# A new instruction order on all engines in a fused attention and mixture-of-experts layer

## The edit

The work is the same, except that the normalisation of the second norm (`xn2`) moves from VectorE to ScalarE; the selects keep their 1024 and 512 elements. The order changes on four engines:

- TensorE: users of one `ps_w` bank stand further apart; `xn2_T` moves from the last slot of a step to the first slot of the next; `xn_T` and `qkv` work one block further ahead.
- ScalarE: in a slot the PSUM evictions stand ahead of the exponential, the other copies behind it.
- VectorE: the first norm is done five blocks ahead (before: four), the rotary products move from the end of a step to its slot 3, and the row maxima are spread anew between the norm's steps.
- GpSimd: the copy of v and the sum of the rotary products move up.

The steps start one earlier, and more of them stand outside the loop (seven iterations of three steps, before eight). The diff, cut to its core:

```diff
--- before
+++ after
-            def norms(n, has, between):
-
+            def norm_parts(n, has):
                 tile = lambda b: lambda t: x_sb[:, bass.ds(b * T + t * D, D)]
-                parts = [(0, n + 4, tile(n + 4), xn), (1, n - 2, lambda t: at[:, t], at),
-                         (2, n - 3, tile(n - 3), xn2)]
-                parts = [p for p in parts if has(p[1])]
-                if not parts:
...
-                    else:
-                        dve.wait_ge(at_ready if q == 1 else x1_ready, b + 1)
-                        settle(dve, dve_passed)
-                    for t in range(TT):
-                        st.did(v.bn_stats(out=ln_st[:, q * TT + t], in_=src(t)))
-                    if q == parts[-1][0]:
-                        between(0)
-                between(1)
+                parts = [(0, n + 5, tile(n + 5)), (1, n - 2, lambda t: at[:, t]), (2, n - 3, tile(n - 3))]
+                return [p for p in parts if has(p[1])]
+
...
+            def norm_rsqrt(n, has, st, parts, between):
+
                 cs = slice(parts[0][0] * TT, parts[-1][0] * TT + TT)
                 if has(n + 4):
-                    wait(dve, xn_ready, n + 4)
-                rsqrt(nc, st, ln_mv[:, cs, 1], ln_y[:, cs], ln_h[:, cs], ln_t[:, cs],
-                      lambda k: between(k + 3))
-                if has(n + 4):
-                    xc = slice(0, TT)
-                    v.scalar_tensor_tensor(ln_b[:, xc], ln_mv[:, xc, 0], -1.0, ln_y[:, xc],
-                                           ALU.mult, ALU.mult).then_inc(xstat_ready, 1)
-                between(RSQRT_STEPS + 3)
+                    wait(dve, xn_ready, n + 5)
+                if has(n - 4):
+                    settle(dve, dve_passed)
+                    wait(dve, xn2_ready, n - 3)
+                rsqrt(nc, st, ln_mv[:, cs, 1], ln_y[:, cs], ln_h[:, cs], ln_t[:, cs], between)
+                v.scalar_tensor_tensor(ln_b[:, cs], ln_mv[:, cs, 0], -1.0, ln_y[:, cs],
+                                       ALU.mult, ALU.mult).then_inc(stats_ready, 1)
...
+            def add_residual(n, st):
+
+                st.wait()
+                row = x_sb[:, bass.ds((n - 2) * T, T)]
+                v.tensor_tensor(row, row, at[:].rearrange("p t d -> p (t d)"), ALU.add)\
+                    .then_inc(x1_ready, 1)
...
             def step(n, par, has):
                 nx = (par + 1) % RING
...
-
+                parts = norm_parts(n, has)
+                st = Steps(dve, norms_step, (n + 5) * NORMS)
                 if has(n + 1):
                     row_max(n + 1, 2)
-                norms(n, has, between)
-                if has(n + 4) and not has(n + 3):
+                for part in parts[:2]:
+                    norm_stats_of(n, st, part)
+                if has(n + 1):
+                    row_max(n + 1, 3)
+                for part in parts[2:]:
+                    norm_stats_of(n, st, part)
+                if has(n - 4):
+                    logits_out(n - 4)
+                if has(n + 1):
+                    row_max(n + 1, 4)
+                if has(n + 5) and not has(n + 4):
                     constants()
+                if has(n + 3):
+                    rotary(n + 3)
+                if has(n + 1):
+                    row_max(n + 1, 5)
+                    shift(n + 1, nx, 0)
+                if has(n - 1):
+                    divide(n - 1, 0)
+                if has(n + 1):
+                    row_max(n + 1, 6)
+                if parts:
+                    norm_aggregate(st, parts)
+
+                def between(k):
+
+                    if has(n + 1) and k in (1, 5, 9):
+                        row_max(n + 1, 7 + k // 4)
+                    if has(n - 1) and k == 5:
+                        divide(n - 1, 1)
+
+                if parts:
+                    norm_rsqrt(n, has, st, parts, between)
+                else:
+                    for k in range(RSQRT_STEPS):
+                        between(k)
+                if has(n + 1):
+                    row_max(n + 1, 10)
+                if parts:
+                    norm_residual(n, has, st)
+                if has(n + 1):
+                    row_max(n + 1, 11)
+                    shift(n + 1, nx, 1)
+                if has(n - 2):
+                    add_residual(n, st)
+                if has(n + 2):
+                    row_max(n + 2, 0)
+                if has(n - 1):
+                    attn_out(n - 1)
                 if has(n + 2):
                     row_max(n + 2, 1)
...
@@ -860,18 +862,17 @@
                     causal(n - 1, G - 1)
                 if has(n + 2):
                     low_parts(n + 2, (par + 2) % RING)
+                    keep_v(n + 2, (par + 2) % RING)
                 if has(n):
                     causal(n, 0)
-                if has(n + 2):
-                    keep_v(n + 2, (par + 2) % RING)
+                if has(n + 3):
+                    sum_rope(n + 3)
                 if has(n):
                     causal(n, 1)
                 if has(n - 4):
                     keep_xn2T(n - 4)
                 if has(n):
                     causal(n, 2)
-                if has(n + 3):
-                    sum_rope(n + 3)
...
+            def scale_xn2(b):
+
+                act.wait_ge(stats_ready, b + 9)
+                wait(act, xn2t_done, b + CREDIT)
+                for t in range(TT):
+                    c = 2 * TT + t
+                    last = s.activation(xn2[:, t], x_sb[:, bass.ds(b * T + t * D, D)], ACT.Identity,
+                                        bias=ln_b[:, c:c + 1], scale=ln_y[:, c:c + 1])
+                last.then_inc(xn2_ready, 1)
...
@@ -1024,42 +1035,44 @@
             def step(n, par, has):
                 i2 = (par + 2) % RING
                 for u in range(NU):
-                    if has(n):
-                        exps(n, u)
-                    if has(n - 4) and u == 0:
-                        evict_xn2T(n - 4)
                     if has(n - 1) and u == 0:
                         evict_oT(n - 1, 2)
-                    if has(n + 2) and u == 0:
-                        high_parts(n + 2, i2, 0)
                     if has(n) and u == 1:
                         evict_q(n, 1)
-                    if has(n + 2) and u == 1:
-                        high_parts(n + 2, i2, 1)
-                    if has(n + 3) and u == 2:
-                        scale_x(n + 3)
+                    if has(n - 4) and u == 1:
+                        evict_xn2T(n - 4)
                     if has(n - 1) and u == 3:
                         evict_oT(n - 1, 3)
-                    if has(n + 2) and u == 4:
+                    if has(n + 2) and u == 6:
                         evict_k(n + 2, i2, 0)
-                    if has(n + 2) and u == 5:
-                        evict_k(n + 2, i2, 1)
-                    if has(n + 2) and u == 6:
-                        evict_q_max(n + 2, 0)
                     if has(n) and u == 6:
                         evict_oT(n, 0)
-                    if has(n + 1) and u == 7:
+                    if has(n + 2) and u == 7:
+                        evict_k(n + 2, i2, 1)
+                    if has(n + 1) and u == 8:
                         evict_q(n + 1, 0)
-                    if has(n + 3) and u == 8:
-                        evict_xnT(n + 3)
-                    if has(n - 1) and u == 8:
+                    if has(n + 2) and u == 9:
+                        evict_q_max(n + 2, 0)
+                    if has(n - 1) and u == 9:
                         evict_otokT(n - 1)
                     if has(n) and u == 9:
                         evict_oT(n, 1)
-                    if has(n + 3) and u == 11:
+                    if has(n + 2) and u == 10:
+                        evict_q_max(n + 2, 1)
+                    if has(n + 4) and u == 11:
+                        evict_xnT(n + 4)
+                    if has(n):
+                        exps(n, u)
+                    if has(n + 2) and u == 0:
+                        high_parts(n + 2, i2, 0)
+                    if has(n + 2) and u == 1:
+                        high_parts(n + 2, i2, 1)
+                    if has(n + 4) and u == 2:
+                        scale_x(n + 4)
+                    if has(n + 3) and u == 4:
                         evict_v(n + 3)
-                    if has(n + 2) and u == 11:
-                        evict_q_max(n + 2, 1)
+                    if has(n - 3) and u == 10:
...
@@ -1123,9 +1136,11 @@
             def xn_T(b):
                 pe.wait_ge(xn_ready, b + 1)
-                wait(pe, qT_ready, 2 * b - 3)
-                if isinstance(b, int) and b == 1:
-                    pe.wait_ge(qtmax_ready, 1)
+                if isinstance(b, int) and b < 2:
+                    wait(pe, rope_parts, b)
+                    wait(pe, vraw_ready, b)
+                else:
+                    pe.wait_ge(qtmax_ready, 2 * b - 3)
                 for t in range(TT):
```

(140 more changed lines are left out.)

## The computation

```python
# x: [32, 256, 128]; 16 heads of 8; window of 128 keys; LN has no weights
h = LN(x)
q, k = rotary(h @ Wq.T), rotary(h @ Wk.T); v = h @ Wv.T
s = q @ k.T * 8**-0.5, masked where key > query or key < query - 127
x = x + LN(softmax(s) @ v @ Wo.T + bo)
t = LN(x)                                    # 8192 tokens
e = argmax(softmax(t @ router_w + router_b)) # 8 experts
rank = number of earlier tokens with the same e
y = rank < 160 ? relu(t @ w1[e] + b1[e]) @ w2[e] + b2[e]
               : relu(t @ ow1 + ob1) @ ow2 + ob2
out = x + LN(y)
```

## Where the time went without the edit

| | before |
|---|---|
| median of 3 launches (lowest to highest) | 1017.0 us (1016.92 to 1019.81) |
| the profiled launch, its own time | 1020.83 us |
| span of the profile | 1019.1 us |
| TensorE matmul busy | 814.6 us (80%) |
| VectorE busy | 755.6 us (74%) |
| ScalarE busy | 522.8 us (51%) |
| GpSimd busy | 443.8 us (44%) |
| mean granted TensorE clock | 0.904 of full speed |

### One profiled run, no edit

How to read it: one execution, slowest core, us unless ns; L and a number is a source line. 1 busy time by engine, 2 the same in 40 slices (tenths; PEclk the granted TensorE clock), 3 DMA queues, 4 the chain that set the end, 5 groups by cost and what they waited for, 6 DMA issues and landing times. The chain is left out here.

```text
span 1019.1 us, 20547 instructions
## 1 busy us (share of the span) xinstructions
PE 814.6 (80%) x5569; PEld 527.4 (52%) x5650; DVE 755.6 (74%) x2432; ACT 522.8 (51%) x1126; POOL 443.8 (44%) x580
## 2 busy tenths in 40 slices
PE   1788888888798888888888888888888669999280
PEld 0355555555555555555555555555555356677270
DVE  6677887777767777777777677777787558886582
ACT  1466655555555566556556555556555314432251
POOL 5254444444434444444444344444443215776514
PEclk9799997999979999889999799999999869999595
DMA  8122221111111111111111111111211082111110
GB/s 250 49 54 52 49 49 40 45 47 46 41 41 41 41 41 41 41 41 44 46 44 41 41 42 48 44 41 44 49 48 37 0 245 66 42 31 42 46 58 21
DMA packets 68485, 54.35 MB, mean 53 GB/s; under 512 B 12576, under 2 KB 63520, under 8 KB 68448
## 3 DMA queue, kind: packets, MB, share of 16 engines
q1 hardware_dynamic: 63456, 48.75, 18.5%
q10 hardware_dynamic: 1872, 3.80, 1.3%
q0 software_dynamic: 3120, 1.35, 0.7%
HBM read 11.24 MB, written 9.08 MB: 20 GB/s over the span
## 5 line engine op out<-in xcount | busy, mean ns | idle before, releaser
L1001 ACT ACTIVATE probs<-ps_s 128x512 f32<-128x512 f32 x384 | 229.5, 599 | 278.9 <-PE ps_s L1203 274.9
L463 DVE TENSOR_REDUCE neg_max<-ps_a 128x2 f32<-128x512 f32 (+1 forms) x384 | 262.9, 686 | 118.6 <-PE ps_a L1189 115.9
L846 POOL TENSOR_SCALAR_AFFINE_SELECT probs<-probs 128x1024 f32<-128x1024 f32 x128 | 140.6, 1098 | 257.1 <-ACT probs L1001 257.1
L1189 PE MATMUL ps_a<-k_diag,qT_max 128*128 128x512 f32 x384 | 244.6, 638 | 1.6 <-DVE neg_max L463 1.6
L1203 PE MATMUL ps_s<-q_diag,kT 128*128 128x512 f32 x384 | 210.3, 549 | 0.3 <-ACT probs L1001 0.2
L1188 PE MATMUL ps_a<-mask_sb,eye_b 128*128 128x512 bf16 x304 | 129.2, 425 | 2.5 <-DVE neg_max L463 2.5
L1145 PE MATMUL ps_w<-eye_r,aug 128*128 128x128 f32 x768 | 101.7, 261 | 33.3 <-ACT qT_max L980 23.6
L1145 PEld LDWEIGHTS ps_w<-eye_r,aug 128*128 128x128 f32 x768 | 90.3, 151 | 72.7 <-ACT qT_max L980 28.7
L1203 PEld LDWEIGHTS ps_s<-q_diag,kT 128*128 128x128 f32 x384 | 78.9, 206 | 25.8 <-issue 13.5
L820 POOL TENSOR_TENSOR rope<-rope_c,rope_s 128x512 f32<-128x512 f32 x32 | 40.7, 1272 | 113.8 <-DVE rope_s L449 113.8
L1189 PEld LDWEIGHTS ps_a<-k_diag,qT_max 128*128 128x128 f32 x384 | 86.6, 226 | 0.8 <-issue 0.7
(11 more groups left out here) (153 smaller groups left out, 1422.6 us busy)
## 6 DMA issues: line engine op xcount, KB each, us to landing
k_diag<-kT SPq DMA_DIRECT2D x256, 64.0 KB, 2.0
q_diag<-qT SPq DMA_DIRECT2D x256, 64.0 KB, 2.0
x_dram<-x_sb SPq DMA_DIRECT2D x1, 4096.0 KB, 16.9
out_x<-fin SPq DMA_DIRECT2D x16, 256.0 KB
w_sb<-in_w SPq DMA_DIRECT2D x8, 256.0 KB, 4.0
slot_tok<-lot_tok,lot_slot POOLq DMA_INDIRECT x64
probs<-in_masks SPq DMA_DIRECT2D x1, 512.0 KB, 10.9
ow_sb<-in_ow SPq DMA_DIRECT2D x2, 256.0 KB, 14.4
```

Source lines behind the costliest of these rows:

```text
L463: v.tensor_reduce(o, i, AX.X, ALU.max, negate=True).then_inc(max_done, 1)
L846: gp.affine_select(out=d, in_=d, compare_op=ALU.is_ge, fill=zero, base=0, pattern=[[0, HG], [0, 2], [1, P]], channel_multiplier=-1)
L1001: s.activation(o, i, ACT.Exp, scale=SM_SCALE).then_inc(exp_done, 1)
L1189: mm(bank, q, keys, start=False, stop=True).then_inc(sa_done, 1)
```

## Timing with the edit

The kernel now needs 11.0% less time.

| | before | after |
|---|---|---|
| median (lowest to highest), 4 launches each | 1018.4 us (1016.92 to 1024.5) | 907.1 us (906.48 to 908.13) |
| ratio, 95% interval | 1 | 0.8898 (0.8859 to 0.8937) |
| the profiled launch, its own time | 1020.83 us | 906.48 us |
| first and last score matmul (`ps_s`) starts | 50.4 and 796.1 us | 58.7 and 684.6 us |

What follows compares the result with a forecast made beforehand. TensorE was taken to set the attention stage's pace, closely followed by VectorE. About 3.0 of 5.8 us per step, 93 us over 31 steps, less about 1 us for one more lead-in step, gave 925 us (885 to 970).

Steps and rivals of the forecast that it cites:

- the wait for xn2: Attention stage: TensorE idles 2.0 us per step ahead of the transpose of xn2, waiting for VectorE; the change removes it.
- the half clock: Attention stage: about a fifth of a step (4.9 us) runs at half speed; full speed would do it in 2.4 us.
- 5.8 us of loss: TensorE's loss per attention step: 3.4 us idle plus 2.4 us half clock; about 3.0 us counted as gain.
- The waits for the PSUM banks: TensorE idles 0.9 us per step before aug transposes for a ps_w bank; bank users get one or two slots for evictions.
- One more lead-in step: Fill ahead of the attention steps: one more step there costs about 1 us.
- The new wait that was foreseen: Attention steps: three engines this close, coupled through banks only two deep, will not run without new waits; no separate size.
- 18.6: Attention step in us on TensorE alone: 24.4 less 3.4 idle and 2.4 half clock.
- The cut to about a half: Attention steps: only about 3.0 of the 5.8 us counted as gain, for a step of 21.4 us.
- the forecast 93: Gain in us over 31 attention steps, with a step at 21.4 us.
- The way to a slower kernel: Exponentials behind up to three evictions, bunched row maxima, half clock kept: about 1 us more a step, 1048 us; chance 0.04.

## Afterwards

### Why the prediction was right, and where it was not

The forecast was 925 us (885 to 970); the median is 907.1 us, for 1018.4 before. The main cause of the gain is that TensorE no longer stands idle for xn2 and no longer falls to half clock behind that gap: this part alone took 89 us off the old kernel.

**The main cause, as forecast.** The prediction put the wait for xn2 at 2.0 us per step and the half clock, whose stretches begin behind it, at 2.4 us, of 5.8 us of loss in all. Moving xn2 alone to ScalarE, with its transpose in the next step's first slot, took the old kernel from 1019.0 to 930.0 us: 89 us, for 111 with the whole change, with the wait at 0.0 and the granted clock at 1.00. Undone alone in the new kernel it cost 44 us (951.4 us), with the clock still at 1.00. So its worth depends on what else waits: in the new kernel the eviction order is worth nearly as much (42 us), and the evictions first without the xn2 part were not tried on the old kernel.

**The clock: right in cause; its size came back in full only with the other waits gone.** The prediction put the half clock at 2.4 us per step and counted it in full beside the idle time. With the gap filled by useless matmuls the granted clock rose from 0.91 to 1.00, and TensorE's busy time without them fell from 20.8 to 18.8 us per step. But the kernel took 992.0 us, only 27 us or 0.9 us per step less: idle time and filling together grew by 0.9 us per step, 0.6 of it a wait for ScalarE's eviction of `oT`, because TensorE got there sooner. In the changed kernel TensorE is busy 184.90 / 200 of 20.2 us, 18.7 us per step, and idle 1.5 us for 3.6: there both the 2.1 us of busy time and 2.1 us of idle time are gone from the step. The Trainium skill, TensorE: Matmul & The Clock Gate, section Terms, gives the penalty as throttled time times (1 - K/N), with K/N the share of clock pulses passed. By that rule, with a fifth of a step of 24.4 us at half clock, it would be an estimated 2.4 us. TensorE's busy time agrees roughly, with 2.0 and 2.1 us; the time of the kernel does not where only the clock is given back, with 0.9 us.

**The waits for the PSUM banks: right that they go, wrong about what takes them away.** The prediction credited the one or two slots that the bank users get for their evictions, and named exponentials behind evictions only as a danger. The eviction order is what does it. With xn2 moved and the evictions first, but TensorE's slots, VectorE's and GpSimd's order as before, the kernel took 872.3 us, 58 us less than with xn2 alone, and no wait for an eviction of `qT_max`, `qT` or `oT` was left. With the wide spacing and the exponentials first it took 948.7 us, 42 us more than the changed kernel, and 1.4 us per step of waiting for evictions was back. An exponential needs 0.6 us and has two banks; an eviction stuck behind it holds up TensorE itself.

**The rest of the new order costs time.** This the prediction did not see. Between 872.3 and 907.1 us lie the slots of TensorE, and with them the slots of ScalarE's evictions, the order of VectorE and GpSimd, the first norm five blocks ahead, and the loop with more steps outside it. Of those 35 us, 8.4 lie in the fill and 26 in the steps: the exponentials run from 50.8 to 651.1 us in the faster kernel and from 59.2 to 685.7 us in the changed one. Which of these differences makes up the 26 us was not tried separately, and so the cause stays open. The profile shows that the changed kernel waits 1.4 us per step for the division on VectorE, and the faster one not at all, and that VectorE is busy 17.9 us per step in the one and 17.2 us in the other, for the same work. Moving that division up by itself gave back only 8.5 us, and 0.8 us per step of waiting, most of it for the row maxima, stood in place of the 1.4.

**The fill: mis-sized.** One more lead-in step was put at about 1 us; it took 8.3 us. The timelines of TensorE, before and after, show two causes:

```profile
19.78 0.66 PE L1130 MATMUL ps_w<-eye_f,xn 128*128 128x128 f32 x2 [19.78 <-DVE mask_sb L436]
```

```profile
23.37 0.69 PE L1145 MATMUL ps_w<-eye_f,xn 128*128 128x128 f32 x2 [23.37 <-ACT xn L945]
...
29.39 0.66 PE L1145 MATMUL ps_w<-eye_f,xn 128*128 128x128 f32 x2 [1.94 <-ACT v_raw L967]
30.51 2.93 PE L1158 MATMUL ps_w<-w_sb,xnT 128*128 128x384 f32 x4 [0.46 <-ACT xnT L962]
35.96 1.23 PE L1165 MATMUL ps_w<-eye_r,aug 128*128 128x128 f32 x8 [2.52 <-ACT v_raw L967]
```

The first transposed input starts 3.6 us later. VectorE now makes the constants, for which it waits for a DMA until 18.7 us, ahead of the first norm's mean and variance (19.6 us, for 5.7 us before). And the second block's projection now stands ahead of the first block's key transposes, which also wait for that block's copy of v (2.52 us): they start at 35.96 us, where before they started at 28.9 us.

**The sum.** The 5.8 us of loss per step (3.4 idle, 2.4 clock) were taken at 3.0 us, for new waits; a step fell by 24.4 - 20.2 = 4.2 us. The new wait that was foreseen came, as 1.4 us for the division: 18.6 + 1.4 = 20.0 us. The cut to about a half was too deep: 119.8 us were won in the steps for the forecast 93 (the steps near the ends of the stage are shorter than 24.4 us, so it is less than 31 times 4.2). Less 8.3 for the fill, the time came out 18 us below the forecast. That it lies inside the range is in part luck: the cut was a judgement read from no row, and the 35 us that the rest of the order costs were not in the sum. The way to a slower kernel, exponentials held up behind evictions, did not occur at all: in the changed kernel TensorE waited 0.5 us in all for exponentials, ScalarE 48.0 us for scores, and the evictions ahead were a gain in both orders (58 and 42 us).

### What to carry to other kernels

Put what frees a bank for the engine that sets the pace ahead of work with a buffer to spare: that order alone was worth 58 and 42 us here, and wider spacing did not replace it. Try the parts of such a change one by one: two parts of this change make a kernel of 872.3 us, all of them one of 907.1 us. What a half clock costs in busy time comes back in the kernel's time only as far as no other wait takes its place: alone the clock gave 0.9 us per step of about 2, and with the other waits gone all of it.

### What the runs showed of the hardware

- A gap of TensorE of 2.0 us once per step of 24.4 us was followed by 3 to 10 us at half clock, in every step from 157 to 700 us; the gap of 2.1 us at 134.7 us was not, the clock stayed at 1.00 behind it. Gaps of 1.4 and 0.6 us per step (the new order with xn2 undone) were not either: the granted clock was 1.00 from 200 to 600 us.
- The residual add on VectorE (`x_sb<-x_sb,at`, 128x256 f32, both inputs in SBUF) took 1070 ns in the median before, 797 ns in the kernel of 872.3 us and 425 ns after. Before, it stood beside GpSimd's select, as the timelines of VectorE and GpSimd in the kernel before show:

```profile
419.75 1.07 DVE L545 TENSOR_TENSOR x_sb<-x_sb,at 128x256 f32 x1
```

```profile
419.45 1.10 POOL L846 TENSOR_SCALAR_AFFINE_SELECT probs<-probs 128x1024 f32<-128x1024 f32 x1 [4.31 <-ACT probs L1001]
```

- The shift's subtraction (128x16, between 190 and 1216 ns after) took 1.21 us in the step looked at, beside GpSimd's sum of the rotary products; it ended when that did. The timelines of the kernel after:

```profile
405.06 1.21 DVE L472 TENSOR_TENSOR aug<-neg_max,aug 128x16 fp32r<-128x16 f32 x1
```

```profile
404.96 1.27 POOL L822 TENSOR_TENSOR rope<-rope_c,rope_s 128x512 f32<-128x512 f32 x1
```

The Trainium skill, SBUF — State Buffer, section Who interferes with whom, says that a VectorE instruction with two SBUF inputs contends with a GpSimd instruction that reads SBUF, and calls the port pair that they share an exclusive lock. The traces agree: 1.07 for 0.42 us and 1.21 for 0.19 us. The new order did not move the residual add's cost to the shift, whose subtraction was as slow before: from 200 to 600 us it took 749 ns on average before and 701 ns after. What grew lies elsewhere: the last product of the norm (`ln_b`, 128x6) took 554 ns in the changed kernel, for 155 ns in the kernel of 872.3 us, and at 433.56 us it stood beside GpSimd's select of 512 elements, which started at 433.47 us and took 0.63 us.
